# A convolution made from raw rows ahead of its normalisation, and a router moved ahead of the last layer

## The chip, the cores and the metric

The kernel runs on the 8 cores of one Trainium2 chip, each with its own share of the rows and no traffic between cores. The time of a run is device microseconds of the slowest core. The kernel before takes 45.28 us, the median of three runs (45.19 to 45.53). All clock times below count from the start of the profiled span of core 4.

## The reference, cut to what matters

`x` is (4, 512, 128), the context (4, 32, 128). Four residual layers follow one another:

```
x = x + attention(layernorm(x), ctx)                   # 16 heads, 32 keys
x = x + moe0(layernorm(x))                             # 8 experts 128x128, the best 2, with bias
x = x + memory(ctx, layernorm(x))                      # shift, and a strided convolution
x = x + moe1(layernorm(x))                             # 8 experts, width 176, silu gate, the best 2
```

In the third layer, with `n = layernorm(x)`, `conv_w` (4, 128, 128) and stride 4:

```
old         = short_mem[:, :t]                         # rows of the memory, here rows of n
compression = conv(old, conv_w, stride 4, VALID) + conv_b
new         = concat(n's rows moved up, compression | context rows at the end)
```

A layernorm is `(x - mean) * rstd` by row. The convolution takes 16 of a core's rows, in 4 groups of 4, and gives 4 rows.

## The kernel before, in words

Each core holds 256 rows in two tiles of 128 rows by 128 channels, HEAD and TAIL, always worked in the order TAIL, HEAD (`ORDER`). The program is one block with a hand-written stream for each engine; semaphores alone tie them together, and each engine runs its stream strictly in the order written. SyncE (SP) issues every load in the first microseconds and the store at the end.

The stages around the change:

- **Second input** (`x2`). TensorE sums the weighted experts of the second layer into `ps_mix` (identity products of what ScalarE has scaled, L878, and a bias product, L881); VectorE adds its own half and writes `x2` (L634).
- **Norm 2.** VectorE takes `bn_stats` and `bn_aggr` (L460, L465), GpSimd raises the variance to -1/2 (`rstd`, `deviation`, L308), VectorE writes `xn` (L476).
- **Third layer.** Everything is summed in one bank per tile, `ps_moved`: context rows and the convolution bias put in place by products with 0/1 matrices (L886, L887), `x2` itself (L892), `xn` shifted by a product with a shifted identity (L899 for TAIL, L904 for HEAD), and for HEAD the convolution. For that the 16 old rows of `xn` TAIL are transposed (L898), copied by ScalarE into `convZ` at the last four columns of 128 (L422), and four products with `conv_w` add 128 rows of which four are not zero (L902).
- **Norm 3.** VectorE reads `ps_moved` for the statistics, writes the centred rows `xc` (L469) and the normalised rows `xn` (L669), and copies the tile to `x3` for the residual. TensorE transposes `xc` for the router (L909) and `xn` for the experts (L830); ScalarE copies the transposed tiles to SBUF (`x1T_hi` L368, `xc1T` L426).
- **Last layer.** `first(c)` makes eleven chunks, each six products 128x256 (three passes for each of w1 and w3, L711, L712, L715). After the first chunk stand two router products (`route_logits`, L925) and the HEAD residual (L913). `spread_gates` follows chunk 4, then `second(c)` sums the result. The ring of banks makes chunk 6 and later wait for VectorE's `gated`.

`keep_clock(bank, n)` issues n products of zeros 128x256 (L721) so that TensorE is not left idle: two before L898, four before the HEAD transpose.

## Time and profile before

| | |
|---|---|
| median of three runs | 45.28 us |
| profiled execution, its own time | 45.09 us |
| its span (core 4, the slowest) | 43.3 us |
| spans of the eight cores | 42.6 to 43.3 us |
| TensorE busy (share of the span) | 38.3 us (88%) |
| VectorE, GpSimd, ScalarE busy | 67%, 55%, 45% |

The profiled execution lies 1.79 us above its span, which is what lies around the kernel, and 0.19 us below the median. The page lists busy time by engine. The chain of waits follows the work that ended last back from the end of the program; a stretch belongs to it if it was what the next one waited for. TensorE's rows: an fp32 product has two rows (two halves), an fp32r product or a transpose has one. Their ends are modelled and products overlap, so the distance between two starts is the pace, and the duration is the time from start to result. A timeline row with x8 runs from the first start to the last end. "idle" in brackets is how long the engine had stood still before, and who released it.

### The profile page before, as it was taken

The numbers are of one execution on the slowest core, as the hardware profiler recorded it, in microseconds if no ns is written. First come the engines' busy times: TensorE is split into PE (matmuls) and PEld (weight loads), VectorE is DVE, ScalarE is ACT, GpSimd is POOL, SyncE is SP. The second block draws the span as 40 slices with busy tenths as digits, with TensorE's granted clock in tenths as the row PEclk, the third lists the DMA queues.
The fourth block names the chain that finished last, engine by engine and source line by source line (L and its number), as shares of the span: only waits on it lengthen the run. The fifth ranks groups of instructions, "written<-read, shape, count | busy, mean of one in ns | idle before, by whom it ended". The sixth has DMA issues, their size and how long they took to land.

```text
span 43.3 us, 802 instructions; the slowest of 8 cores (42.6 to 43.3 us)
## 1 busy us (share of the span) xinstructions
PE 38.3 (88%) x260; PEld 34.6 (80%) x260; DVE 28.9 (67%) x112; ACT 19.5 (45%) x52; POOL 23.9 (55%) x35
## 2 busy tenths in 40 slices
PE   0999997998999989999999999699999999999600
PEld 0999895896987959778998985499999999999200
DVE  2757486995073877999876697519549999994000
ACT  3950225045605547379960101604997999100300
POOL 5707205979992089629943245992393499910000
PEclk9999999999999999999999999999999999999999
DMA  0265989799998820000000000000000000000012
GB/s 0 74 199 30 290 300 261 203 270 312 291 340 306 292 91 15 0 8 0 0 0 0 0 0 0 0 8 0 0 0 0 15 0 0 0 0 0 0 44 77
DMA packets 1350, 3.71 MB, mean 86 GB/s; under 512 B 169, under 2 KB 578, under 8 KB 1346
## 3 DMA queue, kind: packets, MB, share of 16 engines
q1 hardware_dynamic: 1346, 3.66, 29.3%
q8 instruction: 2, 0.03, 0.3%
q14 instruction: 2, 0.02, 0.1%
HBM read 3.53 MB, written 0.13 MB: 84 GB/s over the span
## 4 chain that ended last, share of the span: by engine, by line
PE 78%; DVE 5%; ACT 4%; issue 3%; POOL 3%; POOLq 0%
PE banks L721 10%; PE banks L711 8%; PE banks L715 7%; PE banks L712 7%; PE bank L952 5%; PE banks L791 5%; PE banks L878 4%; POOL rstd L308 3%; PE bank L712 2%; PE bank L711 2%; PE bank L715 2%; PE banks L741 2%; PE banks L830 2%; DVE xc L469 1%; DVE bn L460 1%
## 5 line engine op out<-in xcount | busy, mean ns | idle before, releaser
L312 POOL TENSOR_TENSOR w_lo<-w_in,w_hi 128x384 fp32r<-128x384 f32 (+2 forms) x7 | 8.8, 1279 | 3.2 <-DVE gate_wide L533 1.6
L308 POOL TENSOR_TENSOR rstd<-mean_var,minus_half 128x1 f32<-128x1 f32 (+1 forms) x7 | 4.0, 569 | 6.1 <-DVE mean_var L465 6.1
L711 PE MATMUL banks<-x1T_hi,w_hi 128*128 128x256 f32 x22 | 6.4, 290 | 0.4 <-ACT x1T_hi L368 0.4
L721 PE MATMUL banks<-idle_operand 128*128 128x256 f32 x20 | 5.4, 428 | 1.2 <-DVE idle_operand L538 1.2
L715 PE MATMUL banks<-x1T_lo,w_hi 128*128 128x256 f32 x22 | 6.2, 281 | 0.0
L712 PE MATMUL banks<-x1T_hi,w_lo 128*128 128x256 f32 x22 | 6.1, 278 | 0.0
L721 PEld LDWEIGHTS banks<-idle_operand 128*128 128x128 f32 x20 | 4.5, 318 | 1.2 <-DVE idle_operand L538 1.2
L357 POOL TENSOR_TENSOR hidden_lo<-hidden,hidden_hi 128x512 fp32r<-128x512 f32 x3 | 3.9, 1296 | 1.4 <-ACT hidden_hi L435 1.3
L711 PEld LDWEIGHTS banks<-x1T_hi,w_hi 128*128 128x128 f32 x22 | 4.1, 188 | 0.6 <-ACT x1T_hi L368 0.6
L682 DVE TENSOR_TENSOR gated<-banks,silu_h 128x512 f32<-128x512 f32 (+1 forms) x6 | 3.8, 638 | 1.1 <-ACT silu_h L431 1.1
L715 PEld LDWEIGHTS banks<-x1T_lo,w_hi 128*128 128x128 f32 x22 | 4.1, 188 | 0.0
L712 PEld LDWEIGHTS banks<-x1T_hi,w_lo 128*128 128x128 f32 x22 | 4.1, 188 | 0.0
L689 DVE TENSOR_TENSOR hidden<-bank,gated 128x512 f32<-128x512 f32 (+1 forms) x6 | 3.9, 647 | 0.2
L431 ACT ACTIVATE silu_h<-banks 128x256 f32<-128x256 f32 x11 | 3.7, 384 | 0.5 <-PE banks L715 0.3
L363 ACT ACTIVATE w_hi<-w_in 128x640 fp32r<-128x640 f32 (+1 forms) x4 | 3.1, 779 | 0.0
L312 POOL TENSOR_TENSOR ffn_lo<-ffn_in,ffn_hi 128x512 fp32r<-128x512 f32 (+1 forms) x2 | 2.7, 1349 | 0.4 <-DVE ffn_hi L589 0.4
L952 PE MATMUL bank<-hidden,w_in 128*128 128x256 f32 x10 | 2.5, 379 | 0.0
L878 PE MATMUL banks<-weighted,diagonals 128*128 128x128 f32 x16 | 2.4, 284 | 0.0
L327 POOL TENSOR_TENSOR K_all_lo<-KT_lo,head_mask 128x512 fp32r<-128x512 f32 x1 | 1.0, 1047 | 2.3 <-DVE KT_lo L571 2.3
L460 DVE BATCH_NORM_STATS2 bn<-banks 128x6 f32<-128x128 f32 x4 | 1.2, 299 | 1.5 <-PE banks L899 0.7
L878 PEld LDWEIGHTS banks<-weighted,diagonals 128*128 128x128 f32 x16 | 2.1, 189 | 0.1
L791 PEld LDWEIGHTS banks<-V_aug,probsT 128*128 128x128 f32 x16 | 1.9, 191 | 0.3 <-ACT probsT L395 0.3
(187 smaller groups left out, 99.9 us busy)
## 6 DMA issues: line engine op xcount, KB each, us to landing
w_in<-w_pack SPq DMA_DIRECT2D x3, 704.0 KB, 9.5
ffn_in<-ffn_pack SPq DMA_DIRECT2D x1, 520.0 KB, 4.0
vo_in<-vo_pack SPq DMA_DIRECT2D x1, 256.0 KB, 2.7
conv_w<-conv_pack SPq DMA_DIRECT2D x1, 256.0 KB, 11.0
qk_in<-qk_pack SPq DMA_DIRECT2D x1, 160.0 KB, 2.3
x<-x_rows SPq DMA_DIRECT2D x1, 128.0 KB, 2.1
out<-yT SPq DMA_DIRECT2D x1, 128.0 KB, 1.7
rows<-bias_rows SPq DMA_DIRECT2D x1, 1.0 KB
```

Source lines behind the costliest of these rows:

```text
L308: pool.tensor_tensor(rstd[:, k, at], mean_var[:, k, at, 1], minus_half[:, at], ALU.pow).then_inc(rstd_ready[k], 1)
L312: pool.tensor_tensor(part[lo][:, at], whole[:, at], part[hi][:, at].bitcast(f32), ALU.subtract).then_inc(low_ready, 1)
L357: pool.tensor_tensor(hidden_p[lo][:, PAIRS[n], :], hidden[:, PAIRS[n], :], hidden_p[hi][:, PAIRS[n], :].bitcast(f32), ALU.subtract).then_i ...
L682: dve.tensor_tensor(gated[:, PAIRS[n], :], h_banks(PAIRS[n], 1), silu_h[:, PAIRS[n], :], ALU.mult).then_inc(gated_ready, 1)
L689: dve.tensor_tensor(hidden[:, PAIRS[n], :], ps_gate[:, 0:S].unsqueeze(1).broadcast_to([P, width, S]), gated[:, PAIRS[n], :], ALU.mult).the ...
L711: pe.matmul(o, lhs[hi], rhs[hi], start=start, stop=False)
L712: pe.matmul(o, lhs[lo], rhs[hi], start=False, stop=False)
L715: return pe.matmul(o, lhs[hi], rhs[lo], start=False, stop=stop)
L721: pe.matmul(free_bank[:, 0:S], idle_operand[:, 0:P], idle_operand[:, :], start=True, stop=True)
L791: last = pe.matmul(ps_pv[t][:, at:at + H4 * VW], probsT[:, c, cols(t)], flat(V_aug[:, c, :, :]), start=True, stop=True)
L878: last = pe.matmul(ps_mix[t][:, 0:D], ident, weighted[:, t, e - DVE_E, :], start=(e == DVE_E), stop=(e == E - 1))
L952: pe.matmul(ps_y[:, 0:S], w2_in[:, P * c:P * c + P], hidden[:, c, :], start=False, stop=(c == SECOND[-1])).then_inc(y_psum, 1)
```

## The change

- **The convolution starts from raw rows.** The 16 old rows of `x2` TAIL (not `xn`) are transposed as soon as `x2` TAIL exists, ahead of the last weighted product of HEAD. ScalarE copies them to `old_T`; a product with `centring` (the identity minus 1/128) takes the mean away; ScalarE copies that into `convZ`, now 16 columns per tap; four products with `conv_w` give 16 rows in a bank of their own, which ScalarE copies to `conv_out`. GpSimd multiplies the 0/1 rows `place_rows` by the rows' `rstd` (`place_scaled`), and one product of `place_scaled` with `conv_out` puts the scaled sum in its four rows of HEAD.
- **The copies to `x3` go from VectorE to ScalarE**, one after each tile's variance; VectorE's centring waits for them, since both read the same bank. `xn` is normalised straight from `ps_moved`, in place of a scaling of `xc`.
- **The residual and the router products go ahead of the last layer**: residual TAIL, three products of zeros (before: four), residual HEAD, both `xc` transposes, both router products, and then the two `xn` transposes. The two products of zeros in the stretch before are gone, and ScalarE copies `xc1T` tile by tile ahead of `x1T_hi`.
- HEAD's expert bias goes ahead of its weighted experts. The new constants are made by GpSimd and VectorE early in the program, and the memset of `convZ` shrinks from 512 columns to 68.

```diff
+        centring, place_rows = sb("centring", [P, P]), sb("place_rows", [P, P])
+        old_T = sb("old_T", [P, CTX])
+        convZ = sb("convZ", [P, CONV * (CTX + 1)])
+        conv_out, place_scaled = sb("conv_out", [P, D]), sb("place_scaled", [P, P])
...
+        ps_old, ps_conv, ps_moved = bank[7], bank[6], {HEAD: bank[3], TAIL: bank[2]}
+        ps_xcT = {HEAD: bank[7], TAIL: bank[5]}
...
@@ gpsimd
+            pool.memset(place_rows[:, 0:P - COMP], 0.0).then_inc(place_rows_ready, 1)
...
-            pool.memset(convZ[:, :, :], 0.0).then_inc(convZ_zeroed, 1)
+            pool.memset(convZ[:, :], 0.0).then_inc(convZ_zeroed, 1)
+            pool.wait_ge(ident_ready, 1)
+            pool.tensor_scalar(centring[:, :], ident, 1.0 / D, None, ALU.subtract).then_inc(centring_ready, 1)
...
-            deviation(2)
-            deviation(3)
+            deviation(2, TAIL)
+            pool.wait_ge(rstd_ready[2], turn(TAIL))
+            pool.wait_ge(place_rows_ready, 2)
+            pool.tensor_scalar(place_scaled[0:CTX, :], place_rows[0:CTX, :], rstd[0:CTX, 2, TAIL:TAIL + 1], None, ALU.mult
+                               ).then_inc(place_scaled_ready, 1)
+            deviation(2, HEAD)
+            deviation(3, TAIL)
+            deviation(3, HEAD)
...
@@ scalar
+            act.wait_ge(old_psum, 1)
+            act.activation(old_T[:, :], ps_old[:, 0:CTX], ACT.Copy).then_inc(old_ready, 1)
+            act.wait_ge(convZ_psum, 1)
+            act.wait_ge(convZ_zeroed, 1)
+            act.activation(convZ[:, :].rearrange("p (j s) -> p j s", j=CONV)[:, :, 0:CTX:CONV],
+                           ps_old[:, CTX:2 * CTX].rearrange("p (c j) -> p j c", j=CONV), ACT.Copy).then_inc(convZ_ready, 1)
             act.wait_ge(ld_w2, 16)
             high_part(w2_p, w2_in, PIECES[0], w2_hi)
...
+            act.wait_ge(conv_psum, 1)
+            act.activation(conv_out[0:CTX, :], ps_conv[0:CTX, 0:D], ACT.Copy).then_inc(conv_ready, 1)
+            for t in ORDER:
+                act.wait_ge(var_ready[3], turn(t))
+                act.activation(x3[:, t, :], ps_moved[t][:, 0:D], ACT.Copy).then_inc(x3_ready, 1)
+            for t in ORDER:
+                act.wait_ge(xcT_psum, turn(t))
+                act.activation(xc1T[:, cols(t)], ps_xcT[t][:, 0:P], ACT.Copy).then_inc(xcT_ready, 1)
             x_high(1)
-            act.wait_ge(xcT_psum, TILES)
-            act.activation(xc1T[:, :], ps_xcT[:, 0:S], ACT.Copy).then_inc(xcT_ready, 1)
...
@@ vector
+            for t in ORDER:
+                dve.wait_ge(moved_psum, turn(t))
+                variance(3, t, moments(3, ps3[t], t))
+            for t in ORDER:
+                dve.wait_ge(var_ready[3], turn(t))
+                dve.wait_ge(x3_ready, turn(t))
+                centre(1, ps3[t], t)
+            for t in ORDER:
+                normalise(3, ps3[t], t)
...
@@ tensor
+            for e in range(DVE_E, E - 1):
+                add_weighted(TAIL, e)
+            add_bias(TAIL)
+            add_weighted(TAIL, E - 1).then_inc(mix_psum, 1)
+            add_bias(HEAD)
+            for e in range(DVE_E, E - 1):
+                add_weighted(HEAD, e)
+            pe.wait_ge(x2_ready, turn(TAIL))
+            pe.transpose(ps_old[:, 0:CTX], x2[0:CTX, TAIL, :], ident[0:CTX, 0:CTX]).then_inc(old_psum, 1)
+            add_weighted(HEAD, E - 1).then_inc(mix_psum, 1)
...
-            centred_transposed(TAIL)
             residual(TAIL)
-            keep_clock(bank[7], 4)
-            centred_transposed(HEAD)
-            transposed(1, xn[NORM[1]], xn_ready[NORM[1]])
+            keep_clock(bank[7], 3)
+            residual(HEAD)
+            for t in ORDER:
+                centred_transposed(t)
...
+            route_logits()
+            transposed(1, xn[NORM[1]], xn_ready[NORM[1]])
...
-                if c == 0:
-                    route_logits()
-                    residual(HEAD)
```

**TensorE, third layer.** Before, from HEAD's bias product to the HEAD tile's last product (L902 is the convolution, L899 and L904 the shifts):

```order
L881 MATMUL banks<-be_pad,gate0T 128x128 [waits gateT_ready]
L878 MATMUL banks<-weighted,diagonals 128x128 [waits weighted_ready]
L886 MATMUL banks<-ctx_pad,diagonals 128x128 [waits ld_ctx,places_ready]
L887 MATMUL banks<-rows,place_conv 128x128
L892 MATMUL banks<-x,diagonals 128x128 [waits x2_ready,ld_conv]
L892 MATMUL banks<-x,diagonals 128x128 [waits x2_ready]
L721 MATMUL banks<-idle_operand 128x256 x2
L898 MATMUL banks<-diagonals,xn 128x16 [waits xn_ready2]
L899 MATMUL banks<-xn,diagonals 128x128
L902 MATMUL banks<-conv_w,convZ 128x128 [waits convZ_ready]
L902 MATMUL banks<-conv_w,convZ 128x128 x3
L904 MATMUL banks<-xn,diagonals 128x128 [waits xn_ready2]
```

Now (L905 is the transpose of the old rows, L914 the centring, L928 the convolution, L934 its placing, L922 the shifts):

```order
L905 MATMUL bank<-diagonals,x 128x16 [waits x2_ready]
L890 MATMUL banks<-weighted,diagonals 128x128 [waits weighted_ready]
L910 MATMUL banks<-ctx_pad,diagonals 128x128 [waits ld_ctx,places_ready]
L911 MATMUL banks<-rows,place_conv 128x128
L914 MATMUL bank<-old_T,centring 128x16 [waits old_ready,centring_ready]
L918 MATMUL banks<-x,diagonals 128x128 [waits x2_ready]
L928 MATMUL bank<-conv_w,convZ 16x128 [waits convZ_ready,ld_conv]
L928 MATMUL bank<-conv_w,convZ 16x128 x3
L918 MATMUL banks<-x,diagonals 128x128 [waits x2_ready]
L922 MATMUL banks<-xn,diagonals 128x128 [waits xn_ready2]
L934 MATMUL banks<-conv_out,place_scaled 128x128 [waits place_scaled_ready,conv_ready]
L922 MATMUL banks<-xn,diagonals 128x128 [waits xn_ready2]
```

The convolution stands ahead of both shifts, TAIL's among them, which stood ahead of it; one product waits for `conv_ready` between the shifts.

**TensorE, ahead of the last layer.** Before, the rows from the HEAD `xc` transpose (L909) through the first chunk, its router products (L925) and residual (L913):

```order
L909 MATMUL banks<-diagonals,xc 128x128 [waits centred1]
L830 MATMUL banks<-diagonals,xn 128x128 [waits xn_ready3] x2
L711 MATMUL banks<-x1T_hi,w_hi 128x256 [waits w1_lo_s,xT_hi_s1]
L712 MATMUL banks<-x1T_hi,w_lo 128x256
L715 MATMUL banks<-x1T_lo,w_hi 128x256 [waits xT_lo_s1]
L711 MATMUL banks<-x1T_hi,w_hi 128x256 [waits w3_lo_s]
L712 MATMUL banks<-x1T_hi,w_lo 128x256
L715 MATMUL banks<-x1T_lo,w_hi 128x256
L925 MATMUL banks<-ffn_in,xc1T 128x8 [waits xcT_ready]
L925 MATMUL banks<-ffn_in,xc1T 128x8
L913 MATMUL bank<-diagonals,x 128x128 [waits x3_ready]
```

Now (L944 residual, L940 `xc` transposes, L956 router products, L843 `xn` transposes, L724 the first chunk):

```order
L944 MATMUL bank<-diagonals,x 128x128 [waits x3_ready]
L734 MATMUL bank<-idle_operand 128x256 x3
L944 MATMUL bank<-diagonals,x 128x128 [waits x3_ready]
L940 MATMUL banks<-diagonals,xc 128x128 [waits centred1]
L940 MATMUL bank<-diagonals,xc 128x128 [waits centred1]
L956 MATMUL banks<-ffn_in,xc1T 128x8 [waits xcT_ready] x2
L843 MATMUL banks<-diagonals,xn 128x128 [waits xn_ready3] x2
L724 MATMUL banks<-x1T_hi,w_hi 128x256 [waits w1_lo_s,xT_hi_s1]
L725 MATMUL banks<-x1T_hi,w_lo 128x256
L728 MATMUL banks<-x1T_lo,w_hi 128x256 [waits xT_lo_s1]
```

The first chunk is no longer followed by router products or a residual; the `xn` transposes stand behind the router products and so behind the wait for `xcT_ready`.

**ScalarE, the same stretch.** Before:

```order
L411 ACTIVATE weighted<-banks,weight 128x128 x3
L363 ACTIVATE w_hi<-w_in 128x768 [waits ld_w2]
L422 ACTIVATE convZ<-banks 128x4x4 [waits convZ_zeroed,convZ_psum]
L368 ACTIVATE x1T_hi<-banks 128x128 [waits xT_psum1] x2
L426 ACTIVATE xc1T<-banks 128x256 [waits xcT_psum]
```

Now (x is `x3` in L446):

```order
L427 ACTIVATE weighted<-banks,weight 128x128 x3
L435 ACTIVATE old_T<-bank 128x16 [waits old_psum]
L438 ACTIVATE convZ<-bank 128x4x4 [waits convZ_zeroed,convZ_psum]
L379 ACTIVATE w_hi<-w_in 128x768 [waits ld_w2]
L443 ACTIVATE conv_out<-bank 16x128 [waits conv_psum]
L446 ACTIVATE x<-banks 128x128 [waits var_ready3] x2
L449 ACTIVATE xc1T<-banks 128x128 [waits xcT_psum]
L449 ACTIVATE xc1T<-bank 128x128 [waits xcT_psum]
L384 ACTIVATE x1T_hi<-banks 128x128 [waits xT_psum1] x2
L388 ACTIVATE ex<-below 128x20 [waits below_ready1]
```

Four copies stand between `conv_out` and the first `x1T_hi`.

## Rows read from the trace of the kernel before

**Rows 1.** The page: span, and the chain's shares by engine.
```profile
span 43.3 us, 802 instructions; the slowest of 8 cores (42.6 to 43.3 us)
...
PE 78%; DVE 5%; ACT 4%; issue 3%; POOL 3%; POOLq 0%
```

**Rows 2.** The cores: span and mean granted TensorE clock, the slowest core.
```profile
core 4: 43.3 us, clock 1.000
```

**Rows 3.** The chain of waits: start us, us, engine, output, line, xcount.
```profile
7.24 0.47 PE banks L741
...
8.15 0.23 PE banks L741
...
24.18 0.30 DVE bn L460
...
26.02 0.55 POOL rstd L308
...
26.94 0.34 PE banks L830
...
27.31 0.28 ACT x1T_hi L368
...
27.64 0.39 PE banks L711
...
28.70 0.35 PE banks L925 x4
29.05 0.32 PE bank L913 x2
...
33.06 0.11 PE banks L711
...
40.78 0.38 ACT yT L442
```

**Rows 4.** TensorE's timeline: start us, us, engine, line, operation, output<-input, sizes, xcount.
```profile
20.77 1.16 PE L878 MATMUL banks<-weighted,diagonals 128*128 128x128 f32 x8
...
22.00 0.39 PE L878 MATMUL banks<-weighted,diagonals 128*128 128x128 f32 x2
...
23.99 1.16 PE L902 MATMUL banks<-conv_w,convZ 128*128 128x128 f32 x8
24.99 0.39 PE L904 MATMUL banks<-xn,diagonals 128*128 128x128 f32 x2
...
26.43 0.33 PE L909 MATMUL banks<-diagonals,xc 128*128 128x128 f32 x1
```

**Rows 5.** ScalarE's timeline, the third layer's stretch.
```profile
20.55 1.09 ACT L411 ACTIVATE weighted<-banks,weight 128x128 f32<-128x128 f32 x4
21.55 0.83 ACT L363 ACTIVATE w_hi<-w_in 128x768 fp32r<-128x768 f32 x1
23.76 0.18 ACT L422 ACTIVATE convZ<-banks 128x16 f32<-128x16 f32 x1 [1.38 <-PE banks L898]
```

**Rows 6.** VectorE's timeline, from the second input on.
```profile
21.29 0.29 DVE L634 TENSOR_TENSOR x<-banks,mixed 128x128 f32<-128x128 f32 x1 [0.18 <-PE banks L878]
...
24.39 0.33 DVE L476 TENSOR_SCALAR xn<-x,mean_var,rstd 128x128 f32<-128x128 f32 x1
...
25.74 0.20 DVE L465 BATCH_NORM_AGGREGATE mean_var<-bn 128x2 f32<-128x9 f32 x1
...
26.03 0.34 DVE L469 TENSOR_SCALAR xc<-banks,mean_var 128x128 f32<-128x128 f32 x1
...
32.01 0.69 DVE L682 TENSOR_TENSOR gated<-banks,silu_h 128x512 f32<-128x512 f32 x1 [1.07 <-ACT silu_h L431]
```

**Rows 7.** TensorE's timeline, the last fp32 products of the last layer.
```profile
39.29 1.46 PE L952 MATMUL bank<-hidden,w_in 128*128 128x256 f32 x6
```

**Rows 8.** GpSimd's timeline: the power of one variance column.
```profile
22.35 0.54 POOL L308 TENSOR_TENSOR rstd<-mean_var,minus_half 128x1 f32<-128x1 f32 x1 [0.57 <-DVE mean_var L465]
```

**Rows 9.** GpSimd's timeline: a memset of 128 columns, early.
```profile
1.67 0.20 POOL L319 MEMSET ones<- 128x128 f32 x1
```

More of the change, by code:

```diff
@@ L199, in block_program @@
         ps_gate0T, ps_mix = bank[3], {HEAD: bank[0], TAIL: bank[1]}
-        ps_convZ, ps_moved = pair[4][:, 1, :], {HEAD: bank[3], TAIL: bank[2]}
-        ps_xcT = pair[4][:, 1, :]
+        ps_old, ps_conv, ps_moved = bank[7], bank[6], {HEAD: bank[3], TAIL: bank[2]}
+        ps_xcT = {HEAD: bank[7], TAIL: bank[5]}
         ps_gate, ps_y = bank[7], bank[6]
@@ L321, in _ @@
             pool.memset(ctx_pad[:, :], 0.0).then_inc(pads_zeroed, 1)
-            deviation(0)
+            deviation(0, TAIL)
+            deviation(0, HEAD)
             pool.wait_ge(xn_ready[0], TILES)
@@ L887, in _ @@
             pe.matmul(ps_moved[HEAD][:, 0:D], place_conv[:, :], conv_b, start=True, stop=False)
-            pe.wait_ge(ld_conv, 16)
+            pe.wait_ge(centring_ready, 1)
+            pe.wait_ge(old_ready, 1)
+            pe.matmul(ps_old[:, CTX:2 * CTX], centring[:, :], old_T[:, :], start=True, stop=True).then_inc(convZ_psum, 1)
             def add_second_input(t):
@@ L892, in add_second_input, with add_shifted @@
                 pe.matmul(ps_moved[t][:, 0:D], ident, x2[:, t, :], start=False, stop=False)
-            for t in ORDER:
-                add_second_input(t)
-            keep_clock(bank[0], 2)
-            pe.wait_ge(xn_ready[2], turn(TAIL))
-            pe.transpose(ps_convZ[:, 0:CTX], xn[2][0:CTX, TAIL, :], ident[0:CTX, 0:CTX]).then_inc(convZ_psum, 1)
-            pe.matmul(ps_moved[TAIL][:, 0:D], shift[TAIL], xn[2][:, TAIL, :], start=False, stop=True).then_inc(moved_psum, 1)
+            def add_shifted(t):
+                pe.wait_ge(xn_ready[2], turn(t))
+                pe.matmul(ps_moved[t][:, 0:D], shift[t], xn[2][:, t, :], start=False, stop=True).then_inc(moved_psum, 1)
+            add_second_input(TAIL)
+            pe.wait_ge(ld_conv, 16)
             pe.wait_ge(convZ_ready, 1)
             for j in range(CONV):
-                pe.matmul(ps_moved[HEAD][:, 0:D], convZ[:, j, :], conv_w[:, j, :], start=False, stop=False)
-            pe.wait_ge(xn_ready[2], turn(HEAD))
-            pe.matmul(ps_moved[HEAD][:, 0:D], shift[HEAD], xn[2][:, HEAD, :], start=False, stop=True).then_inc(moved_psum, 1)
+                last = pe.matmul(ps_conv[0:CTX, 0:D], convZ[:, CTX * j:CTX * j + CTX], conv_w[:, j, :], start=(j == 0), stop=(j == CONV - 1))
+            last.then_inc(conv_psum, 1)
+            add_second_input(HEAD)
+            add_shifted(TAIL)
+            pe.wait_ge(conv_ready, 1)
+            pe.wait_ge(place_scaled_ready, 1)
+            pe.matmul(ps_moved[HEAD][:, 0:D], place_scaled[0:CTX, :], conv_out[0:CTX, :], start=False, stop=False)
+            add_shifted(HEAD)
             def centred_transposed(t):
                 pe.wait_ge(centred[1], turn(t))
-                pe.transpose(ps_xcT[:, cols(t)], xc[1][:, t, :], ident).then_inc(xcT_psum, 1)
+                pe.transpose(ps_xcT[t][:, 0:P], xc[1][:, t, :], ident).then_inc(xcT_psum, 1)
             def residual(t):
```

61 lines of the change are left out of this document (20 added, 41 removed).

## The prediction

> **What bounds the kernel now.** The page comes first: 78% of the chain that ended last is TensorE, in a span of 43.3 us [rows 1]. The rest is where the answer lies, so I read the chain in order of time, and then each engine's timeline over the third layer. The chain is TensorE's own work up to the last layer's first product at 27.64 except for hand-overs: HEAD's statistics at 24.18, a power on GpSimd from 26.02, a transpose from 26.94, ScalarE's copy from 27.31. From 27.64 to the final copy at 40.78 it is TensorE without a gap, with four router halves (0.35 us) and two residual halves (0.32 us) after the first chunk [rows 3]. Two numbers therefore decide: when the last layer's first product starts, and how much work stands behind it. VectorE's first `gated` ends at 32.01 + 0.69 = 32.70 and its user, chunk 6, starts at 33.06 [rows 3, 6], so the last layer is bound by TensorE with 0.36 us to spare, and a later start only adds to that.
>
> The profiled execution took 45.09 us for its span of 43.3, 0.19 under the median 45.28. The sum is made against the span and then added to both.
>
> **What goes.** Router products and HEAD residual leave the stretch where TensorE never waits: 0.35 + 0.32 = **-0.67 us** [rows 3]. The rest of the change has to deliver the first product at 27.64, or this is eaten.
>
> **What comes, step by step.** The hand-over from a copy's end to the product waiting for it is 0.05 us (27.31 + 0.28 to 27.64), and the first product after a wait lasts some 0.1 longer [rows 3]. Halves of 128 columns follow each other at 0.11 to 0.125 us (eight in 1.00, from 23.99 to 24.99) [rows 4].
>
> 1. *Experts' sum.* HEAD's last weighted product starts at 22.00 although its input is ready at 20.55 + 1.09 = 21.64 [rows 4, 5]. HEAD's bias now fills an earlier wait, and the transpose of the old rows takes its place ahead of that last product. It still starts at about 22.00: nothing. `x2` TAIL is there at 21.29 + 0.29 = 21.58 [rows 6], so the transpose, at about 21.88, does not wait.
> 2. *Raw rows to `convZ`.* That transpose needs at most 0.33 (the full-width one [rows 4]): 22.21. ScalarE is free from 21.64 and copies 16 columns in 0.18 [rows 5]: 22.43. TensorE meanwhile does the last weighted product and two placing products, 0.22 each: 22.66. The centring product takes two halves and is in by 23.05, the second copy by 23.26, the convolution starts at **23.31**, against 23.99 before: 0.68 earlier.
> 3. *The queue behind it.* TAIL's shift used to stand ahead of the convolution and now stands behind it. Eight halves 1.00, `x2` HEAD 0.22, TAIL's shift 0.22: TAIL is complete at about 24.9, where its statistics began at 24.18 [rows 3]. The new detour of the convolution: last half begins 24.19, result 24.47, `conv_out` copied in 0.28: 24.80. The placing product waits for it until 24.85, and HEAD's shift behind that ends at about **25.48**. Before it ended at 24.99 + 0.39 = 25.38 [rows 4]. The head start of 0.68 is spent on the extra product, the extra copy and its wait: +0.10 (bounds -0.1, if halves run at 0.11 and hand-overs cost 0.03, to +0.2).
> 4. *Norm 3.* HEAD's variance was in at 25.74 + 0.20 = 25.94 [rows 6]; now 26.04. VectorE may not centre until ScalarE has copied `x3` HEAD from the same bank: 26.07 to 26.35. Centring (0.34 [rows 6]) ends 26.73. Before, it stood at 26.03 to 26.37: **+0.36**, the first new wait. The two normalisations follow at a pace of 0.25 (0.33 each [rows 6]) and HEAD's is in at 27.21. The copy of `x3` that VectorE sheds cost nothing on the chain.
> 5. *Router ahead of the `xn` transposes.* TensorE does the HEAD residual at 26.40, TAIL's `xc` transpose at 26.67, HEAD's at 26.78, in by 27.11. ScalarE copies TAIL 27.03 to 27.31 and HEAD, at its pace of 0.25 [rows 5], to 27.56. HEAD's router product goes at 27.61 and, with the slow first half, the `xn` transposes behind it at 27.84 and 27.94. They were ready to go at 27.21. This is the **second new wait, 0.6 us**: one copy and one product stand between, on strictly ordered engines. Results by 28.24, two copies to 28.73, first product at **28.77**: +1.13.
>
> Sum: +1.13 - 0.67 = **+0.46 us**. Span 43.76, profiled execution 45.55, median 45.28 + 0.46 = **45.74**. With the favourable ends of every hand-over the first product starts at 28.40 (+0.1 in all), with the unfavourable ones at 28.95 (+0.65): 45.4 to 45.95 for this case.
>
> *Costed at nothing.* The earlier router result does not speed up the last layer: VectorE reaches the route only after both `x1T_lo`, about 29.0, as before, so gates and silu come at their old times while TensorE comes 0.46 later; chunk 6's slack grows. `place_scaled` lies between the memset's 0.20 and the power's 0.54 [rows 8, 9]; I take 0.3, nearer the memset, since it is one plain pass. It delays HEAD's power only if it ends after HEAD's variance (about 23.3, against 22.35 + 0.54 + 0.3 = 23.2), and `xn` HEAD is wanted only at 25.1; without that cover it would cost up to 0.54. The early memset and `centring` replace most of a larger memset, in idle time of GpSimd. `xn` from the bank instead of from `xc` is some 0.05 longer and hidden by the router wait. The three products of zeros run while TensorE waits for `x3` HEAD.
>
> **Rival 1, faster: the router's way is not the last one.** If HEAD's `xc1T` copy ended by 27.2 instead of 27.56, the router product would slip in ahead of `xn` HEAD, and only `xn` would count: 27.21, transpose 0.34, copy 0.28 with hand-overs, first product at 27.9. That is +0.26 - 0.67 = -0.41: **44.87**; if the earlier convolution also brought HEAD's tile 0.3 forward, 44.6. It decides once the chain through `x3` HEAD, centring, transpose and copy is 0.35 shorter than worked out. For it: the convolution does start 0.68 earlier. Against it: every link has its row. Chance 0.13.
>
> **Rival 2, a wash: the new convolution runs faster.** Its stationary side has 16 columns, not 128. Were weight loads what paces these halves, eight might take 0.5: result at 24.0, `conv_out` behind ScalarE's big copy (23.26 + 0.83 = 24.09) to 24.37, HEAD complete at 25.08, 0.4 earlier than worked out: +0.06, **45.34**. Against it: the fp32 halves with 256 moving columns and a 128-wide stationary side run six in 39.29 to 40.75, 0.22 apart [rows 7], twice the pace of 128 moving columns, so the moving side alone accounts for 0.11. Chance 0.18. The Trainium skill (TensorE: Matmul & The Clock Gate, LDWEIGHTS) has the load go by the number of columns, 16 in an eighth of the time of 128, which speaks for this rival; by that rule alone the sum would be its 45.34.
>
> **Rival 3, much slower: the clock falls.** The granted clock reads 1.000 [rows 2], the 2.4 GHz level, yet the same product 128x512 takes 0.47 at 7.24 and 0.23 at 8.15 [rows 3]: before 8 us TensorE ran at half its pace, after that never. The change takes away three products of zeros and leaves TensorE mostly waiting from 25.5 to 28.8. Should it enter the last layer at the slow pace, six products of a chunk cost 6 x 0.12 more, and three chunks +2.2: **47.9**. Against it: TensorE still has some fourteen pieces of work in that stretch, no wait above 0.8. Chance 0.06. The Trainium skill (TensorE: Matmul & The Clock Gate, Why this matters for your kernels) warns that long idle gaps between bursts of products put the engine back to its lower level, which is this rival.
>
> **How the numbers follow.** Forecast case 0.63, at 45.74; the predicted time is that, **45.75**. About 1% (0.45 us) is what a measurement of this kernel tells from no change, so the forecast stands on that edge: of its 0.63 I put 0.25 within 1% and 0.38 above. Faster by over 1% needs most of rival 1: 0.10. Within 1%: 0.03 + 0.18 + 0.25 = **0.46**. Slower: 0.38 + 0.06 = **0.44**. The range **44.85 to 46.1** takes in the forecast with its bounds, rival 2 and the near end of rival 1, and leaves out the clock's fall and the far end of rival 1; the forecast case's own range is 45.4 to 45.95.
>
> **What will show it.** In the changed kernel's trace: the convolution's first half near 23.3 (step 2); VectorE's statistics of TAIL near 24.9 and HEAD's variance near 26.0 (step 3); centring of HEAD released by ScalarE's `x3` copy near 26.4 (step 4); `xn` transposes idle-released by ScalarE's `xc1T` copy, not by VectorE's `xn`, near 27.8 (step 5); the first product near 28.8 and no gap to the end. A transpose of `xn` released by VectorE shows rival 1, convolution halves 0.06 apart rival 2, chunks of 1.4 us instead of 0.68 rival 3. The forecast is wrong if the first product starts before 28.3, or if chunks after it wait for anything.

## The result, and the profile after

The changed kernel takes **47.33 us**, the median of four runs (47.22 to 50.17), against 45.39 for the kernel before, measured beside it. The ratio is 1.042, with a 95% interval of 1.036 to 1.049. The 50.17 is one execution in which cores 0 and 1 ran at a mean clock of 0.83, and the ratio leaves it out. The prediction said 45.75, in a range of 44.85 to 46.1: wrong. The profiled execution took 47.37 us. From its page, the span, the granted clock in 40 slices of it (in tenths), and the chain's shares by engine, which were PE 78%, DVE 5%, ACT 4% [rows 1]:

```profile
span 45.6 us, 814 instructions; the slowest of 8 cores (44.0 to 45.6 us)
...
PEclk9999999999999999999999999999999988888886
...
PE 83%; ACT 5%; DVE 4%; issue 2%
```

TensorE's share of the chain has grown, and its clock drops a digit eight slices from the end. The view of its cores (span, mean granted TensorE clock):

```profile
core 0: 45.6 us, clock 0.958
...
core 2: 44.0 us, clock 1.000
core 3: 45.1 us, clock 0.962
core 4: 44.2 us, clock 0.996
```

Two cores, 2 and 4, kept the clock that core 4 had before [rows 2]; they span 44.0 and 44.2 us, where 43.76 was predicted. The other six span 44.8 to 45.6. So there are two losses, and they are read on different cores.

**The stretch before the last layer, on core 2, which kept its clock.** The cores do not start together, so both kernels are laid on one mark, the first 128x512 product of the second feed-forward. It starts at 16.23 in core 4 of the kernel before and at 15.92 in core 2 of the changed one: add 0.31 to the times below to compare them with the prediction's. TensorE's timeline (start us, us, line, output<-input, xcount, idle before and its releaser):

```profile
15.92 0.48 PE L860 MATMUL bank<-ffn_hi,x0T_hi 128*128 128x512 f32 x1
...
21.72 0.23 PE L905 MATMUL bank<-diagonals,x 16*128 16x16 f32 x1
21.88 0.49 PE L890 MATMUL banks<-weighted,diagonals 128*128 128x128 f32 x2
22.20 0.39 PE L910 MATMUL banks<-ctx_pad,diagonals 128*128 128x128 f32 x2
22.43 0.39 PE L911 MATMUL banks<-rows,place_conv 128*128 128x128 f32 x2
22.65 0.29 PE L914 MATMUL bank<-old_T,centring 128*128 128x16 f32 x2
22.79 0.47 PE L918 MATMUL banks<-x,diagonals 128*128 128x128 f32 x2
23.32 1.03 PE L928 MATMUL bank<-conv_w,convZ 128*16 128x128 f32 x8
24.29 0.49 PE L918 MATMUL banks<-x,diagonals 128*128 128x128 f32 x2
24.61 0.39 PE L922 MATMUL banks<-xn,diagonals 128*128 128x128 f32 x2
24.93 0.48 PE L934 MATMUL banks<-conv_out,place_scaled 16*128 16x128 f32 x2
25.34 0.49 PE L922 MATMUL banks<-xn,diagonals 128*128 128x128 f32 x2
...
27.72 0.61 PE L956 MATMUL banks<-ffn_in,xc1T 128*128 128x8 f32 x4 [0.18 <-ACT xc1T L449]
28.19 0.42 PE L843 MATMUL banks<-diagonals,xn 128*128 128x128 f32 x2
29.03 0.39 PE L724 MATMUL banks<-x1T_hi,w_hi 128*128 128x256 f32 x1 [0.42 <-ACT x1T_hi L384]
```

HEAD's tile is complete with the second L922 row, at 25.83; the first product of the last layer starts at 29.03. After the mark these are 9.91 and 13.11 us, against 9.15 and 11.41 before. The work that this stretch hands to ScalarE and VectorE, in their timelines:

```profile
22.47 0.29 DVE L660 TENSOR_TENSOR x<-banks,mixed 128x128 f32<-128x128 f32 x1 [0.50 <-PE banks L890]
...
22.98 0.20 ACT L438 ACTIVATE convZ<-bank 128x16 f32<-128x16 f32 x1 [0.81 <-PE bank L914]
...
24.39 0.27 ACT L443 ACTIVATE conv_out<-bank 16x128 f32<-16x128 f32 x1 [0.50 <-PE bank L928]
...
26.43 0.28 ACT L446 ACTIVATE x<-banks 128x128 f32<-128x128 f32 x1 [0.56 <-DVE mean_var L489]
...
26.81 0.35 DVE L493 TENSOR_SCALAR xc<-banks,mean_var 128x128 f32<-128x128 f32 x1 [0.18 <-ACT x L446]
```

From 29.03 on, core 2 loses nothing: its final copy `yT` starts 12.46 us after its first last-layer product, against 13.14 before (40.78 - 27.64 [rows 3]). That is the -0.68 of the router and residual work taken out. The end by latency is +1.02 (25.57 after the mark, against 40.78 - 16.23 = 24.55).

**The last layer, on cores that lost the clock.** Busy time by engine in three stretches, and in the column PEclk the granted clock; core 0, then core 3:

```profile
29.00:32.00 3.00, 2.62 (x21) 2.56 (x22) 2.62 (x15) 1.50 (x4) 1.74 (x2) 1.00 0.00 0
32.00:36.00 4.00, 4.00 (x36) 4.00 (x36) 2.90 (x5) 3.36 (x11) 2.59 (x2) 1.00 0.02 4
36.50:42.00 5.50, 5.50 (x37) 5.22 (x36) 3.92 (x7) 1.49 (x5) 2.64 (x3) 0.82 0.00 0
```

```profile
29.00:32.00 3.00, 3.00 (x15) 3.00 (x15) 2.00 (x12) 2.01 (x4) 1.70 (x2) 0.50 0.00 0
32.00:36.00 4.00, 4.00 (x37) 4.00 (x36) 2.48 (x4) 2.48 (x7) 1.21 (x2) 0.99 0.01 4
36.50:42.00 5.50, 5.50 (x42) 5.29 (x42) 4.31 (x8) 2.04 (x6) 3.19 (x3) 1.00 0.00 0
```

Core 3 (and 5) enters the last layer at a granted clock of 0.50, the 1.2 GHz level, and is back at the 2.4 GHz level at about 32 us. Core 0 (and 1, 6, 7) runs the first chunks at full clock and falls at 35 to 36.5 us to 0.81 of it, and stays there to the end, a value that the profiled execution of the kernel before has on no core. Both forms in single products, core 0 (fall) and core 3 (entry), TensorE's timelines:

```profile
36.23 0.28 PE L725 MATMUL banks<-x1T_hi,w_lo 128*128 128x256 f32 x1
36.34 0.28 PE L728 MATMUL banks<-x1T_lo,w_hi 128*128 128x256 f32 x1
...
38.02 0.30 PE L724 MATMUL bank<-hidden_hi,w_hi 128*128 128x256 f32 x1
38.16 0.30 PE L725 MATMUL bank<-hidden_hi,w_lo 128*128 128x256 f32 x1
```

```profile
28.53 0.46 PE L724 MATMUL banks<-x1T_hi,w_hi 128*128 128x256 f32 x1 [0.43 <-ACT x1T_hi L384]
...
29.48 0.41 PE L725 MATMUL banks<-x1T_hi,w_lo 128*128 128x256 f32 x1
29.69 0.41 PE L728 MATMUL banks<-x1T_lo,w_hi 128*128 128x256 f32 x1
```

Starts are 0.11 to 0.12 apart at full clock, 0.13 to 0.14 at 0.81 and 0.21 at 0.50. From the first last-layer product to `yT` the cores need 12.46 us undisturbed, 13.4 to 13.5 with the 0.81 level (+1.0) and 13.97 with the 0.50 level (+1.5). The Trainium skill (TensorE: Matmul & The Clock Gate, Part 1) describes a peak-current limiter that takes a whole die to 13/16 of the clock, 0.8125, once three of its cores run dense products. The value is the one in the trace; that it takes the whole die is not what this trace shows, since core 2 stays at 1.00 beside core 0, as core 4 beside 6 and 7.

### The profile page after: what moved, and what is told of

It is laid out like the page before. It is cut to its first block, busy times and chain, and to the rows that moved or that the text cites. A ratio compares the mean times of both kernels' runs of the same rounds, so it can differ in the third digit from the quotient of the medians.

```text
span 45.6 us, 814 instructions; the slowest of 8 cores (44.0 to 45.6 us)
## 1 busy us (share of the span) xinstructions
PE 40.3 (88%) x261; PEld 35.5 (78%) x261; DVE 29.3 (64%) x111; ACT 20.5 (45%) x57; POOL 25.1 (55%) x38
## 4 chain that ended last, share of the span: by engine, by line
PE 83%; ACT 5%; DVE 4%; issue 2%
PE banks L734 9%; PE banks L724 7%; PE banks L728 7%; PE banks L725 7%; PE bank L986 6%; PE banks L890 5%; PE banks L804 4%; PE bank L928 2%; PE bank L724 2%; PE bank L728 2%; PE bank L725 2%; PE bank L944 2%; PE bank L751 2%; PE banks L754 2%; PE banks L918 2%
## 5 line engine op out<-in xcount | busy, mean ns | idle before, releaser
L724 PE MATMUL banks<-x1T_hi,w_hi 128*128 128x256 f32 x22 | 6.4, 290 | 0.4 <-ACT x1T_hi L384 0.4
L734 PE MATMUL banks<-idle_operand 128*128 128x256 f32 x18 | 4.9, 440 | 1.2 <-DVE idle_operand L562 1.2
L724 PEld LDWEIGHTS banks<-x1T_hi,w_hi 128*128 128x128 f32 x22 | 4.2, 191 | 0.7 <-ACT x1T_hi L384 0.7
L986 PE MATMUL bank<-hidden,w_in 128*128 128x256 f32 x10 | 3.0, 436 | 0.0
L986 PEld LDWEIGHTS bank<-hidden,w_in 128*128 128x128 f32 x10 | 2.0, 222 | 0.2
```

The source lines that it names most:

```text
L724: pe.matmul(o, lhs[hi], rhs[hi], start=start, stop=False)
L734: pe.matmul(free_bank[:, 0:S], idle_operand[:, 0:P], idle_operand[:, :], start=True, stop=True)
L986: pe.matmul(ps_y[:, 0:S], w2_in[:, P * c:P * c + P], hidden[:, c, :], start=False, stop=(c == SECOND[-1])).then_inc(y_psum, 1)
```

## The experiments

All runs are in one table; a group ran on one chip, with its own runs of the kernel before beside it. "First" and "second" are the starts of the last layer's first and second chunk and "yT" that of the final copy, each after the mark, on a core of the profiled execution that kept its clock to the end (in brackets: the nearest there is, in kernels without one). "Low cores" counts, over all runs of the kernel, the cores whose mean granted clock is under 0.98.

| kernel | us | before | ratio (95%) | first | second | yT | low cores |
|---|---|---|---|---|---|---|---|
| after | 47.33 | 45.39 | 1.042 (1.036-1.049) | 13.11 | 14.03 | 25.6 | 29 of 32 |
| *next group* | | | | | | | |
| before, in all the runs below | | | | 11.41 | 12.90 | 24.6 | 8 of 408 |
| conv_only | 47.41 | 45.41 | 1.043 (1.029-1.057) | 12.34 | 13.82 | 25.5 | 38 of 48 |
| tail_only | 46.78 | 45.41 | 1.036 (1.028-1.043) | 12.49 | 13.42 | 25.0 | 28 of 40 |
| thin | 45.91 | 45.41 | 1.007 (1.001-1.014) | 11.34 | 12.83 | 24.5 | 24 of 80 |
| fill | 47.5 | 45.41 | 1.051 (1.041-1.061) | 13.22 | 14.15 | 25.7 | 22 of 32 |
| *next group* | | | | | | | |
| delay_zero | 46.44 | 45.35 | 1.024 (1.019-1.029) | 12.56 | 13.85 | 25.6 | 0 of 32 |
| delay_start | 45.9 | 45.35 | 1.012 (1.007-1.017) | 11.41 | 12.90 | 24.6 | 0 of 32 |
| fill_real | 46.37 | 45.35 | 1.024 (1.018-1.030) | 13.23 | 14.15 | 25.7 | 0 of 32 |
| resid | 45.31 | 45.35 | 0.999 (0.996-1.002) | 11.41 | 12.68 | 24.6 | 0 of 96 |
| *next group* | | | | | | | |
| after_again | 47.5 | 45.41 | 1.047 (1.040-1.055) | 13.08 | 14.01 | (26.5) | 30 of 32 |
| router_back | 47.54 | 45.41 | 1.047 (medians alone) | 12.65 | 13.93 | (26.7) | 28 of 32 |
| fill_2 | 47.41 | 45.41 | 1.045 (1.033-1.056) | 13.26 | 14.19 | (26.8) | 30 of 32 |
| fill_real_2 | 46.55 | 45.41 | 1.027 (1.017-1.037) | 13.24 | 14.15 | 25.7 | 0 of 32 |
| *next group* | | | | | | | |
| after_third | 47.41 | 45.22 | 1.045 (1.039-1.052) | 13.11 | 14.05 | 25.6 | 30 of 32 |
| swap_real | 47.41 | 45.22 | 1.042 (1.035-1.049) | 13.12 | 14.06 | 25.6 | 36 of 48 |
| late_real | 46.56 | 45.22 | 1.023 (1.016-1.030) | 13.09 | 14.02 | 25.7 | 4 of 40 |
| delay_zero_2 | 46.24 | 45.22 | 1.021 (1.016-1.026) | 12.56 | 13.85 | 25.6 | 0 of 32 |
| *next group* | | | | | | | |
| x2_early | 46.15 | 45.31 | 1.017 (1.014-1.021) | 12.99 | 13.91 | 25.5 | 0 of 32 |
| last_zeros | 47.16 | 45.31 | 1.040 (1.036-1.044) | 14.18 | 14.89 | 26.5 | 0 of 32 |

**conv_only and tail_only: the change in two halves.** The first keeps the convolution from raw rows and leaves residual, router and the third normalisation as they were; the second does the reverse.

> The early convolution alone: the changed kernel up to HEAD's third-layer tile, then norm 3, the residual and the router as before (x3 copied by VectorE, router behind the first chunk). Theory A, the new convolution is the larger part of the latency: HEAD's tile is complete 0.7 to 0.8 us later against the first layer-two expert product than before (8.5 against 7.76), so 45.4 + 0.75 = 46.1 with a clock of 1.0, up to 47 where it falls. Theory B, the loss is all in the tail: HEAD's tile as before, 45.4.

> The tail alone: the convolution as before, with x3 copied by ScalarE, residuals and router products ahead of the last layer. Theory A: the first product comes 1.70 - 0.75 = 0.95 us later and 0.65 is taken away behind it, so +0.3 us, 45.7 with a clock of 1.0, up to 46.7 where it falls. Theory B, the loss is all in the tail: +1.05, 46.4. If the tail alone makes the clock fall, the fall is a matter of its waits, not of the convolution.

The convolution alone brings HEAD's tile to 9.89 after the mark instead of 9.15 (+0.74) and the first product +0.93. The other half brings the first product +1.08 and leaves the end at +0.4 by latency, close to the sum of steps 4 and 5 with the -0.67. The latency that had not been expected is in the first half. Each half alone shows the 0.81 level on most cores, so it belongs to neither.

**thin, fill: is TensorE's idle time what costs the clock?**

```diff
# thin, from before
-            keep_clock(bank[0], 2)
-            keep_clock(bank[7], 4)
# fill, from after: 2 ahead of the convolution, 3 ahead of residual(TAIL),
# 2 ahead of route_logits(), 5 ahead of the last layer
+            keep_clock(bank, n)
```

> The kernel before without its products of zeros ahead of the last layer (two ahead of the transpose of the old rows, four ahead of HEAD's xc transpose). Theory A: some cores show a granted clock of 0.5 for some 3.4 us in the last layer and the time goes to 46.5 to 47; no first product moves by more than 0.1 us. Theory B: no fall, 45.4. If it stays at 45.4, it is not the missing products of zeros alone but the longer waits that make the clock fall.

> The changed kernel with twelve more products of zeros 128x256 in TensorE's waits (2 ahead of the convolution, 3 ahead of the TAIL residual, 2 ahead of the router products, 5 behind the xn transposes); nothing else moved. Theory A, idle TensorE makes the clock fall and the rest is latency: the granted clock stays above 0.99 on every core in most runs, the first product of the last layer stays 11.7 us behind the first layer-two expert product of its core, and the time is 45.4 + 1.05 = 46.4. Theory B, the falls come from power whatever TensorE does there: clocks of 0.96 as in the changed kernel, and 47.3 or more, since zeros only add work.

Without its six products of zeros the kernel before starts the last layer 0.07 earlier, yet loses 0.7%: 24 of 80 cores show a lower mean clock, though none in its profiled execution. The loss is the clock's: the two of its ten executions in which no core was low took 45.23 and 45.42, as the kernel before does. Those products are worth keeping. But twelve more of them in the changed kernel do not bring the clock back; 22 of 32 cores are low, at 0.81 from about 35 us on in the profiled execution. Idle time alone is no explanation of the 0.81.

**delay_zero, delay_start, fill_real, resid.**

```diff
# delay_zero, from before, right ahead of the last layer
+            keep_clock(bank[7], 14)
# delay_start, from before
-    WAKE, STAY = 15, 2
+    WAKE, STAY = 19, 2
# fill_real: fill with every product of zeros in that stretch as
+                    pe.matmul(free_bank[:, 0:S], w1_p[hi][:, 0:P], w1_p[hi][:, 0:S], start=True, stop=True)
# resid, from before: residual(HEAD) ahead of the first chunk instead of behind it
```

> The kernel before with 14 more products of zeros 128x256 between the last xn transpose and the last layer: nothing is computed differently, the first product starts some 0.9 us later. Theory C, a longer light stretch ahead of the dense last layer is what brings the clock level of 0.81 from about 35 us on: clocks of 0.96 in cores that come in pairs, 45.4 + 0.9 + 1.0 = 47.3. Theory D, that level belongs to the operations that the change adds: clocks of 1.0 and 46.3.

> The kernel before with 19 instead of 15 products of zeros at its start, at 0.24 us each: the whole program some 0.9 us later. Theory E, what counts is when the dense last layer lies against the start of the program: clocks of 0.96 and 47.3. Theory C (the light stretch right ahead of it) and D: clocks of 1.0 and 46.2 to 46.3.

> As fill, but the products that fill the waits, and the three of the changed kernel, multiply real weights (a product of w1 with itself into a bank nobody reads) in place of zeros. Theory C, light meaning little switching in TensorE: the level of 0.81 goes away, clocks of 1.0, 45.4 + 1.1 = 46.5. Theory D or E: as fill, 47.5 with clocks of 0.96. More real work could also bring the lower level earlier: above 47.5.

> The kernel before with one step of the change alone: HEAD's residual product moved from behind the first chunk into the wait between the xn transposes and the first product. It needs 0.22 + 0.1 us of that wait, and x3 HEAD is there at 27.08, 0.56 before the first product. So 0.3 us less, 45.1; if the moved work delays the first product or the clock falls, 45.4 or more.

delay_zero is the latency part in pure form: the first product 1.15 later costs 1.0 us, at full clock. Neither it nor delay_start falls, so a later last layer by itself does not bring the 0.81. (In delay_zero the delay is itself a row of fourteen products, which last_zeros, below, shows to keep the clock; fill_real, whose last layer starts later still and without such a row, says the same without that flaw.) fill_real kept the clock in every run, but on another chip than fill; that was repeated below. resid takes 0.22 out of the stretch where the kernel before never waits, and gains nothing. Its chain of waits, core 4, shows where the saving goes:

```profile
32.59 0.24 PE banks L711
...
36.82 0.18 PE bank L711
```

These two products stand at 0.24 and 0.18 instead of the pace of 0.11 to 0.12. For the first, which opens chunk 6, the timelines of the same core show what it waits for, VectorE's first `gated` (32.39); the third line is the same product in the kernel before, core 4:

```profile
31.70 0.69 DVE L682 TENSOR_TENSOR gated<-banks,silu_h 128x512 f32<-128x512 f32 x1 [1.07 <-ACT silu_h L431]
32.45 0.38 PE L711 MATMUL banks<-x1T_hi,w_hi 128*128 128x256 f32 x1
```

```profile
32.89 0.28 PE L711 MATMUL banks<-x1T_hi,w_hi 128*128 128x256 f32 x1
```

Before, it started 0.19 after the end of `gated` (32.70 [rows 6]). The prediction read 0.36 there because it took the product's start, 33.06, from the chain of waits, where the same product stands 0.17 later than in the timeline. Of the 0.19 a hand-over takes 0.05, so 0.14 was free, and a saving of 0.22 uses that up. What the second product waits for is not read here.

**after_again, router_back, fill_2, fill_real_2, on one chip.** router_back puts the router products behind the first chunk again, and `x1T_hi` ahead of `xc1T` on ScalarE.

> The changed kernel once more, on one chip with the three kernels below, because the runs with and without a clock fall so far came from two chips. Theory A (the latency part of the change is about +1.0 us, and the falls of the granted clock to 0.50 and 0.81 add another 1 us): 47.2 to 47.5 with clocks of .95 to .965 on most cores if the falls show here. Rival (the falls belong to the chip and not to the kernel): 46.3 to 46.5 with 1.000 on all cores on a chip where the kernel before also keeps 1.000.

> The changed kernel with its four router products put back behind the first 128 columns of the last layer, and ScalarE's copy of x1T_hi put back ahead of its copy of xc1T; the rest of the change stays. The first last-layer product should then come 12.6 us after the core's first 128x512 product instead of 13.10 (-0.47). Theory A: the router products then stand between the first and the second chunk again, the second chunk starts at most 0.1 us earlier, and the end by latency is within 0.2 us of the changed kernel. Rival (moving the router ahead costs what it delays the first product by): 0.4 to 0.5 us faster than the changed kernel.

> The changed kernel with twelve more matmuls of zeros where TensorE waits between the gates' transposes and the last layer (2 ahead of the convolution, 3 ahead of the TAIL residual, 2 ahead of the router products, 5 ahead of the last layer), a second time and on the chip of the changed kernel. If idle time of TensorE ahead of the last layer is what brings the fall to 0.50, no core shows it here while the changed kernel does; the 0.81 level is expected to stay: 47.3 to 47.6 us. If the chip decides, both kernels keep 1.000 or both lose it.

> As the one before, but the matmuls that fill the waits read real weights (w1) in place of zeros, a second time and on the chip of the changed kernel and of the version with zeros. If operands that are not zero keep both falls away: 46.3 to 46.5 us and clocks of 1.000 while the other two stand at 47.2 to 47.6. If power is what brings the 0.81 level: it comes here too, at least as long: 47.3 to 47.8. If the chip decides: as the other two.

The falls do not belong to the chip: three kernels have 28 to 30 low cores of 32, and the version filled with real operands none, 0.9 us faster than the same number of products of zeros at the same places. Core 2 of both, the stretches 29:35 and 36.5:42; first fill_2, then fill_real_2:

```profile
29.00:35.00 6.00, 6.00 (x52) 5.91 (x52) 4.72 (x19) 4.14 (x11) 3.40 (x3) 1.00 0.01 3
36.50:42.00 5.50, 5.50 (x35) 5.18 (x35) 3.62 (x7) 1.19 (x3) 2.29 (x2) 0.81 0.00 0
```

```profile
29.00:35.00 6.00, 6.00 (x54) 5.96 (x53) 4.71 (x17) 4.40 (x11) 3.39 (x3) 1.00 0.01 3
36.50:42.00 5.50, 4.61 (x31) 3.99 (x30) 3.25 (x6) 1.25 (x4) 1.93 (x2) 1.00 0.00 0
```

The first stretch is busy without a gap in both, and nothing in the programs but the operands of these fifteen products differs (twelve added and the three of the changed kernel). router_back starts its first product 0.45 earlier and its second chunk only 0.1 earlier: what no longer stands in front of the first chunk stands behind it. At 47.54 against 47.5 us the place of the router decides little.

**after_third, swap_real, late_real, delay_zero_2, on one chip.**

```diff
# swap_real, from after: the three products of zeros ahead of residual(HEAD)
-            keep_clock(bank[7], 3)
+            real_work(bank[7], 3)
# late_real, from after: 2 ahead of route_logits(), 5 ahead of the last layer
+            real_work(bank[0], 2)
+            real_work(bank[7], 5)
```

> The changed kernel, as the control on the chip of the three kernels below: 47.3 to 47.6 us with the granted clock at 0.81 from about 35 us into the span on most cores, as on two chips so far.

> The changed kernel with its three matmuls of zeros ahead of the HEAD residual reading real weights (w1) instead; no product is added. Theory O (what TensorE's operands are in the light stretch ahead of the last layer decides): the fall to 0.81 goes or starts later, 46.4 to 47.0. Rival N (the number of real products in the stretch decides, three are too few): unchanged, 47.3 to 47.6.

> The changed kernel with seven matmuls on real weights added, 2 ahead of the router products and 5 ahead of the last layer; the three of zeros ahead of the HEAD residual stay. If real work just ahead of the dense stretch is what keeps the clock: 1.000 on all cores, first last-layer product at most 0.15 us later than in the changed kernel, 46.4 to 46.7. If the whole stretch back to the convolution has to be filled: 0.81 as in the control, 47.3 to 47.6.

> The kernel before with fourteen matmuls of zeros ahead of the last layer, a second time, on the chip of the changed kernel. If a longer stretch without dense real products before the last layer brings the 0.81 level, or its later place in the program does: 47.2 to 47.5 with 0.81 from about 35 us. If the level belongs to what the change adds (the convolution from raw rows, the early router): 1.000 on all cores and 46.4 to 46.6, as on the chip where it ran first.

Three real products in place of three of zeros change little (36 of 48 cores low, against 30 of 32). Seven real products close to the last layer do, where fill has zeros at the same seven places and falls: 4 of 40, in two of five executions (the profiled one has cores 6 and 7 at 0.81). delay_zero_2 keeps the clock on the chip where the changed kernel loses it, so the chip alone does not bring the level.

**x2_early, last_zeros.**

```diff
# x2_early, from late_real
             add_second_input(TAIL)
+            add_second_input(HEAD)
...
             last.then_inc(conv_psum, 1)
-            add_second_input(HEAD)
# last_zeros, from after, right ahead of the last layer
+            keep_clock(bank[7], 14)
```

> late_real (the changed kernel with seven products on real weights) with the products that add HEAD's second input moved from behind the convolution to ahead of it, where TensorE waits for the copy of convZ. Theory Q (the pairs queued behind the convolution at 0.32 us each set when HEAD's tile is complete): HEAD's tile complete at 9.6 after the first 128x512 product instead of 9.90, first last-layer product at 12.8 instead of 13.1, 46.2 to 46.35 us. Rival D (the detour of the convolution through ScalarE's copy sets it): HEAD's tile at 9.8 to 9.9, nothing gained, 46.5 to 46.6.

> The changed kernel with fourteen matmuls of zeros in a row right ahead of the last layer; its first product then comes about 1.1 us later, at 14.2. Theory U (an unbroken row of products right ahead of the last layer keeps the clock, whatever the operands): 1.000 on all cores, 47.3 to 47.6 us from latency alone. Rival O (the operands decide, zeros do nothing): 0.81 in the last layer as in the changed kernel, 48.3 to 48.7.

x2_early fits neither theory in full: against late_real, HEAD's tile is at 9.78 (-0.12) and the first product at 12.99 (-0.11). TensorE and ScalarE on its core 2 (mark at 15.58):

```profile
23.05 1.05 PE L934 MATMUL bank<-conv_w,convZ 128*16 128x128 f32 x8
24.03 0.49 PE L927 MATMUL banks<-xn,diagonals 128*128 128x128 f32 x2
24.45 0.48 PE L939 MATMUL banks<-conv_out,place_scaled 16*128 16x128 f32 x2
24.87 0.49 PE L927 MATMUL banks<-xn,diagonals 128*128 128x128 f32 x2
```

```profile
24.13 0.27 ACT L443 ACTIVATE conv_out<-bank 16x128 f32<-16x128 f32 x1 [0.60 <-PE bank L934]
```

`conv_out` is there at 24.40 and the placing product goes at 24.45: the queue is out of the way, and the detour through ScalarE binds next. In the changed kernel the same product went at 24.93, 0.27 after its input (24.66), where a hand-over takes 0.05: the queue cost 0.22 there. Of that x2_early returned 0.12; its convolution began 0.07 later after the mark (7.47 against 7.40).

last_zeros is the surprise: its first product is 1.07 us later than in the changed kernel, and it is no slower: ratio 1.040 against 1.042 to 1.047. Each of its 32 cores kept the clock:

```profile
28.56 1.92 PE L734 MATMUL bank<-idle_operand 128*128 128x256 f32 x14
30.31 0.28 PE L724 MATMUL banks<-x1T_hi,w_hi 128*128 128x256 f32 x1
```

```profile
36.50:42.00 5.50, 5.50 (x42) 5.31 (x42) 4.37 (x8) 2.14 (x6) 3.24 (x3) 1.00 0.00 0
```

So zeros can keep it as well, in one row of fourteen ahead of the last layer, while twelve added in four groups do not. The changed kernel did not run beside these two. Their chip has the number of the one where it ran as after_again; there, and in its two other series, 29 or 30 of 32 cores were low.

No version beats the kernel before. The best of the changed ones, x2_early, stays 1.7% above it.

## Why the prediction was wrong, step by step

The sum was +1.13 - 0.67 = +0.46. At full clock the measured one is +1.70 to the first product, -0.68 behind it, **+1.0** at the end: about 46.4 us, which is outside the range of 44.85 to 46.1 even before the clock comes in. The falls of the clock add another **0.9 to 1.0** (after_again against fill_real_2: 0.95; core 0 against core 2 of the changed kernel: +1.0 in the last layer). In the prediction's time base (core 2 of the changed kernel plus 0.31):

| step | worked out | measured | off by |
|---|---|---|---|
| what goes | -0.67 | -0.68 | 0.0 |
| 1, last weighted product | 22.00 | 22.19 | +0.19 |
| 2, convolution starts | 23.31 | 23.63 | +0.32 |
| 3, `conv_out` copied | 24.80 | 24.97 | +0.17 |
| 3, placing product starts | 24.85 | 25.24 | +0.39 |
| 3, HEAD's tile complete | 25.48 | 26.14 | **+0.66** |
| 4, HEAD centred | 26.73 | 27.47 | +0.74 |
| 5, `xn` transposes | 27.84 | 28.50 | +0.66 |
| first product | 28.77 | 29.34 | +0.57 |

- **What goes** was right to a hundredth, and nothing waited after the first product in the changed kernel. The slack of 0.36 before chunk 6 was misread, as resid shows (0.19); with the last layer starting later this did no harm.
- **Steps 1 and 2 were too cheap.** The transpose of the old rows pushed the last weighted product back by 0.19, where the prediction had it cost nothing; the pair behind that came 0.32 later, not 0.22. With the copy of `convZ` behind them the convolution started 0.32 late.
- **Step 3 is the term that failed**: +0.10 worked out, within bounds of -0.1 to +0.2; +0.76 measured. Three pieces make the 0.66: the detour's result 0.17 late; 0.22 of queue, because `x2` HEAD and TAIL's shift take 0.32 each and not 0.22; and 0.27 in the last two pairs, since the placing product, with 16 partitions of input, is followed by the shift only after 0.41, and that lasts 0.49 rather than 0.39. The timeline of the kernel before, core 4, has both paces, and the prediction took the cheaper for every pair:

```profile
22.22 0.39 PE L886 MATMUL banks<-ctx_pad,diagonals 128*128 128x128 f32 x2
...
23.49 0.23 PE L898 MATMUL banks<-diagonals,xn 16*128 16x16 f32 x1
23.65 0.49 PE L899 MATMUL banks<-xn,diagonals 128*128 128x128 f32 x2
```

  L886 follows its neighbour after 0.22 (22.00 [rows 4]); L899, behind a transpose of 16 rows, lasts 0.49 and is followed after 0.34 (23.99 [rows 4]). In the changed kernel the pairs at 21.88, 24.29 and 25.34 last 0.49, and each stands right behind a product with a side of 16 (L905, L928, L934). A wait is not what slows them all: `x2` HEAD was there at 22.76, 1.5 us before the pair at 24.29 that reads it. Why the neighbour matters, and whether it is the neighbour, no run tests.
- **Steps 4 and 5 held.** The centring is released by ScalarE's copy (0.18 of idle, above), the transposes by the router product and that by `xc1T`. From HEAD's complete tile to the first product took 3.20 us, against 3.29 worked out; tail_only shows the same part alone. The second new wait was shorter than the 0.6 of the prediction: HEAD's `xn` was ready only at 27.80 on core 2 (VectorE's two normalisations, 27.08 + 0.72), 0.39 before the transposes. They still waited for the router, so rival 1 did not happen.
- **Rival 2 (narrow stationary side)** did not happen: from the first of the eight halves to the piece behind them it is 0.97 us (23.32 to 24.29), against 1.00 with 128 columns [rows 4]. The Trainium skill (TensorE: Matmul & The Clock Gate, LDWEIGHTS) has the load shrink with the columns; if it did here, it was not what paced these halves.
- **Rival 3 (the clock)** was the second step that failed, with a chance of 0.06. It did happen at the 1.2 GHz level on two cores, and cost 1.5 us there rather than 2.2. On four others the clock fell in a form that the prediction did not have, 0.81 in the second half of the last layer. The sum assumed a clock of 1.0, as in [rows 2], for a stretch whose filling the change took away; thin shows that even in the kernel before this filling is worth 0.7%.
- *Costed at nothing*: `place_scaled` took 0.61 us, not 0.3, and was still in time.

**What stays open.** The loss by latency is read from the traces and x2_early returns a part of it; that the narrow products set the pace is not tested. The clock falls in the changed kernel, in both of its halves and with zeros spread over its waits. It holds with real operands spread over them (0 of 64 cores low in fill_real and fill_real_2), nearly with seven of them, and with fourteen products of zeros in one row. That lateness, the chip or idle time alone brings the fall is ruled out; what the granted clock goes by is not settled, nor why core 2 is spared beside core 0.

## What to carry to other kernels

When a change takes work off the bound engine and puts a chain of hand-overs in front of it, look for the pace of each small fp32 pair beside the neighbours that it will have. Here pairs next to a product with a side of 16 took 0.32 to 0.41 us instead of 0.22, several times over, and the step that holds most of them came out 0.66 later than worked out, against the 0.67 that the change took away. Removing work from a dense stretch is worth no more than the slack to the next engine (resid: 0.22 out, nothing gained). And treat filler products as part of the clock's upkeep: read the granted clock per core and per stretch of the changed kernel before anything else is explained, since a median of cores mixes latency with clock.

## What the runs showed of the hardware that I had not expected

- A third value of the granted clock, 0.81, which begins in the middle of the last layer, at 35 to 36.5 us in the changed kernel, and lasts to its end, while a neighbour on the die may stay at 1.00; the last layer then takes 13.4 to 13.5 us where 12.46 is undisturbed.
- Operands matter to it: products at the same places, on real weights instead of zeros, keep it at 1.00 (46.55 against 47.41 us, one chip). With them the changed kernel, given more work for TensorE, is also faster than as it was (47.5). The Trainium skill (TensorE: Matmul & The Clock Gate, Part 1) has the limiter depend on data, with zeros never tripping it; here, of these two, the kernel with zeros is the one that falls, with the real products of the last layer behind them. Zeros do not always lose it, as last_zeros shows (0 of 32 cores low).
- A product with a stationary side of 16 columns is no cheaper in this chain than one of 128: eight halves in 0.97 and 1.00 us. With 16 moving columns it is: the centring pair is followed after 0.14 us (22.65 to 22.79), where full pairs take 0.22. And full pairs right behind a product with a side of 16 last 0.49 us instead of 0.39.
- GpSimd's scaling of 16x128 took 0.61 us and a power of one column 0.54 [rows 8].
